# Taking a subtraction off GpSimd, moving a double turn, and an output product in fp16 halves

## The chip, the cores and the metric

The program runs on one core of a Trainium2 chip. The metric is the device time of one execution in microseconds. The program is one launch of a two-layer network; the change touches three consecutive stages of its second layer.

## The reference

The stages that matter are the first half of layer 1. In words, with `x` of 2 x 48 x 48 x 384 (4608 tokens, 2304 per image):

```
x2   = x1 + gate0*yd[expert0] + gate1*yd[expert1]        # end of the layer before
xn   = layernorm(x2)                                     # over 384 channels
z, xBC, dt = split(xn @ W_in)                            # 768 | 800 | 12
xBC  = silu(depthwise_conv3x3(xBC) + b_conv)             # 768 x | 16 B | 16 C
y    = chunked_scan(xBC, dt, A)  + x * D                 # 12 heads of 64
y    = layernorm(y) * gamma + beta
y    = y * silu(z)
x3   = x2 + y @ W_out                                    # 768 -> 384
```

All arrays are float32. A product of two float32 matrices can be made from three products of float16 parts: each operand is split into a high half (its float16 rounding) and a low half (what is left), and high x high, high x low and low x high are added in PSUM. The kernel does that already in several stages.

## The kernel before

The program is a list of stages. Each stage has its own tiles and semaphores, writes its results to DRAM, and ends in a barrier; every engine has an order of instructions written out by hand, and waits on semaphores. There is no planner: what an engine does next is the next line of its program.

**`mamba_gate` (L1536).** Twelve groups of 384 tokens (three tiles of 128). GpSimd gathers, for each tile, two rows of the layer before by an indirect DMA (L1684, six per group, issued two groups ahead). VectorE adds them to x, and takes mean and variance (L1608 to L1625). GpSimd takes the root (L1695). VectorE normalises (L1628). TensorE transposes nine blocks into one PSUM tile `pt` (L1648). ScalarE copies `pt` to `xt` (float32, L1713), then `xt` to the high half `xh` (L1715) and to the stage's result for the convolution (L1717). GpSimd subtracts `xh` from `xt` for the low half `xl` (L1699), as the last step of its turn: root, six gathers, subtraction. TensorE then makes z and dt from the halves, 54 matmuls per group (L1661), whose results ScalarE turns into `sz` (L1724). TensorE's order is: products of group g, transposes of group g+2. The transposes wait until `pt` has been copied once.

**`mamba_conv` (L1751).** Seven tiles of 128 channels. Six of them are done for each image by itself, which gives twelve turns; the seventh holds the 32 channels of B and C, both images together, and is the thirteenth and last turn. A turn projects six column groups of 384 positions with float32 matmuls (`project`, L1825), ScalarE copies them into a padded image, TensorE makes one of the nine taps (L1836), VectorE five (L1866), ScalarE three (L1887), GpSimd adds the latter (L1805), and ScalarE applies silu (L1895). A turn is split into two halves. TensorE's order is: two column groups of the next turn, second half's tap of this turn, four column groups of the next turn, first half's tap of the next turn. The last turn projects both images, with twice the matmuls; its two sets of weights go into the two weight buffers, so the second is loaded only when the turn before no longer needs that buffer (SP, L1785). SP stores a turn's result after its second half (L1788).

**`mamba_scan` (L1928).** Thirty-six turns; each takes 64 tokens of each image as one tile of 128. All operands are float32. The order of one turn t on each engine:

- TensorE: product of the state (L2086) and within the chunk (L2099) for t+1, update of the state (L2110), transposes of the next x (L2059), transposes of the gated y of turn t (L2122), decays of t+2 (L2076), output product of turn t with `wo` (L2129, six matmuls in two passes each) into the PSUM tile `py`.
- VectorE: add of turn t-1 (L2347), gate of turn t (L2331, L2335, L2339), outputs of t+1 (L2306 to L2327), and for t+2 `xdt` (L2287), `gm` (L2290) and the masked product `m` (L2294).
- ScalarE: copies of x (L2170), copy of the transposed y (L2209), root (L2200), exponentials of the decays (L2193), and the spread (L2188).
- GpSimd: `xde` (L2249) and `xd1` (L2240), started by `xdt`.
- SP: all loads and stores of the scan.

`py` serves in turn for the within-chunk product, the transposed y and the output product. The within-chunk product of a turn waits until the output product before it has been added to x (`added`).

Of the kernel before, what the change touches and what calls it, by code (L numbers as in the profile page):

```python
# [1535 lines left out]
def mamba_gate(nc, c, w, x1, yd, gate, yat, x2, xn_ch, sz, dt_raw):  # L1536
# [3 lines left out]
    with Stage(nc, "g") as s:  # L1540
# [6 lines left out]
        xt = [s.sb(f"xt{u}", [P, DC, G]) for u in range(2)]  # L1547
# [8 lines left out]
        (loaded, root_set, var_ready, rstd_ready, normed, steps, turned, copied, z_ready, gated, high_ready, low_ready, w_split, held, kept, act_held,  # L1556
         dt_out, summed, sum_steps, sp_held) = (s.sem(x) for x in "loaded root_set var_ready rstd_ready normed steps turned copied z_ready gated high_ready "
                    "low_ready w_split held kept act_held dt_out summed sum_steps sp_held".split())
# [28 lines left out]
        def _(dve):  # L1587
# [9 lines left out]
            def norm(g, i, u):  # L1597
# [27 lines left out]
                nc.vector.tensor_scalar(var[:, :], mv[:, :, 1], 1e-6, None, ALU.add).then_inc(var_ready, 1)  # L1625
                dve.wait_ge(rstd_ready, g + 1)
# [3 lines left out]

            norm(0, 0, 0)
            norm(1, 0, 1)
            with dve.Fori(0, NG // 2 - 1) as i:
                for u in range(2):
                    norm(i * 2 + u + 2, i + 1, u)

        @block.tensor
        def _(pe):
# [36 lines left out]
        def _(pool):  # L1675
            pool.sem_inc(low_ready, CREDIT)
# [13 lines left out]
            for g in range(NG):  # L1690
# [7 lines left out]
                pool.wait_ge(high_ready, g + 1)  # L1698
                nc.gpsimd.tensor_tensor(xl[u][:, :, :], xt[u][:, :, :], xh[u][:, :, :], ALU.subtract).then_inc(low_ready, 1)  # L1699

        @block.scalar
        def _(act):
            act.sem_inc(copied, CREDIT)
            act.sem_inc(kept, CREDIT)
# [4 lines left out]
            def copy(g, i, u):  # L1709
                act.wait_ge(turned, ready(g))  # L1710
                act.wait_ge(low_ready, free(g))
                act.wait_ge(kept, free(g))
# [35 lines left out]
CT = -(-CONV // P)  # L1748


def mamba_conv(nc, c, w, xn, xbc, dt_raw, dt_ch):  # L1751
# [3 lines left out]
    with Stage(nc, "v") as s:  # L1755
        wct = [s.sb(f"wct{b}", [P, DC, P]) for b in range(IMAGES)]
# [8 lines left out]
        loaded, dt_moved, zeroed, diag_set, projected, padded, pe_tapped, multiplied, pool_steps, summed, tapped, convolved, active = (s.sem(x) for x in (  # L1765
            "loaded dt_moved zeroed diag_set projected padded pe_tapped multiplied pool_steps summed tapped convolved active".split()))
        block = s.block()
        TURNS = (CT - 1) * IMAGES + 1

        @block.sync  # L1770
        def _(sp):
            for b in range(IMAGES):
                sp.dma_start(wct[b][:, :, :], w["w_x"][0]).then_inc(w_in[b], 16)
# [7 lines left out]
            for turn in range(TURNS):  # L1781
                ct, b = divmod(turn, IMAGES)
                if ct + 1 < CT:
                    sp.wait_ge(projected, (turn + 1) * GI)
                    sp.dma_start(wct[b][:, :, :], w["w_x"][ct + 1 if ct + 2 < CT else ct + 1 + b]).then_inc(w_in[b], 16)  # L1785
                sp.wait_ge(active, 2 * turn + 2)
                if ct < CT - 1:
                    sp.dma_start(xbc[ct, :, b * L:(b + 1) * L], out[b][:, :]).then_inc(stored[b], 16)  # L1788
            for i in range(IMAGES):
                sp.dma_start(xbc[CT - 1, 0:BC, i * L:(i + 1) * L], out[0][i * BC:(i + 1) * BC, :]).then_inc(stored[0], 16)  # L1790
            sp.wait_ge(stored[0], 16 * (CT + 1))
            sp.wait_ge(stored[1], 16 * (CT - 1))
# [18 lines left out]
        def _(pe):  # L1811
            pe.wait_ge(diag_set, 1)

            def project(turn, q):
                ct, b = divmod(turn, IMAGES)
                n = turn * GI + q
                of = (b,) if ct < CT - 1 else range(IMAGES)
                if q == 0:
                    for i in of:
                        pe.wait_ge(w_in[i], ct * 16 + 16)  # L1820
# [3 lines left out]
                for n_term, (i, d) in enumerate(terms):  # L1824
                    ins = nc.tensor.matmul(pi[n % 2][:, 0:G], wct[i][:, d, :], xn[:, d, i * L + q * G:i * L + (q + 1) * G],  # L1825
# [3 lines left out]
            def tap(turn, half):  # L1829
# [3 lines left out]
                for q in range(half * HQ, (half + 1) * HQ):  # L1833
                    for t in PE_TAPS:
                        top, left = q * ROWS + t // 3, t % 3
                        ins = nc.tensor.matmul(acc[:, q, 0:G], diag[:, turn // IMAGES, :], pad[turn % 2][:, top:top + ROWS, left:left + SIDE],  # L1836
# [18 lines left out]
        def _(dve):  # L1855
# [5 lines left out]
            for turn in range(TURNS):  # L1861
                for half in range(2):
                    dve.wait_ge(pe_tapped, turn * 2 + half + 1)
                    into = half_of(acc, half)
                    for t in DVE_TAPS:
                        chain(nc.vector.scalar_tensor_tensor(out=into, in0=window(pad[turn % 2], t, half), scalar=taps[:, turn // IMAGES, t:t + 1],  # L1866
# [5 lines left out]
        def _(act):  # L1872
# [11 lines left out]
            def products(turn, half):  # L1884
                act.wait_ge(padded, turn * GI + (HQ + 1, GI)[half])
                for n, t in enumerate(ACT_TAPS):
                    nc.scalar.activation(half_rows(tmp[turn % 2][:, n, :], half), window(pad[turn % 2], t, half), ACT.Copy,  # L1887
                                         scale=taps[:, turn // IMAGES, t:t + 1]).then_inc(multiplied, 1)

            def silu(turn, half):  # L1890
                ct, b = divmod(turn, IMAGES)
                act.wait_ge(convolved, turn * 2 + half + 1)
                if ct and half == 0:
                    act.wait_ge(stored[b], ct * 16)
# [848 lines left out]
```

## Time and profile before

| | us |
|---|---|
| median of 3 runs (4457.99 to 4459.08) | 4458.3 |
| profiled execution | 4457.63 |
| its span in the trace | 4455.8 |
| TensorE busy, of the span | 3655.3 (82%) |
| VectorE busy | 3168.8 (71%) |
| GpSimd busy | 1965.0 (44%) |
| ScalarE busy | 1848.0 (41%) |
| mean granted clock of TensorE | 0.926 of full |

The shares are means over stages with different limits: three stages of some 170, 270 and 510 us stand next to others that the change does not touch. A stage has to be read by itself: which engine works through its turn without waiting, and what the others wait for.

### The profile page before, as it was taken

How to read it: one execution, taken by the hardware profiler on the slowest of the kernel's cores; microseconds unless marked ns; L12 is line 12 of the kernel's file. 1: busy time of each engine (PE TensorE's matmuls, PEld its weight loads, DVE VectorE, ACT ScalarE, POOL GpSimd, SP SyncE). 2: the span in 40 equal slices, each digit the busy share in tenths (PEclk: the TensorE clock that was granted, in tenths of full speed). 3: DMA queues.
4: the chain of work that ended last, by engine and by line, in shares of the span. 5: the costliest groups of instructions: out<-in, count | busy, mean ns of one | idle time of the engine just before them, and what ended most of it. 6: DMA issues, size and time to landing. Idle time of an engine off the chain costs nothing. (4 is left out here: it accounts for less than half of the span.)

```text
span 4455.8 us, 52649 instructions
## 1 busy us (share of the span) xinstructions
PE 3655.3 (82%) x17886; PEld 2168.4 (49%) x17886; DVE 3168.8 (71%) x3788; ACT 1848.0 (41%) x3116; POOL 1965.0 (44%) x1190
## 2 busy tenths in 40 slices
PE   4677876787678857787868999999978896999968
PEld 3333333334333433334546777777755453666622
DVE  6799969997899879995763333333337595888855
ACT  4544454445544554441222232232315573444433
POOL 4199926996399819991450000000028462222210
PEclk9799988999899979998878999999989997999989
DMA  4176735685377516675877666666648223333321
GB/s 141 44 219 222 210 106 168 216 220 165 94 226 219 145 26 216 219 202 183 294 265 257 228 244 236 235 235 234 244 156 285 90 75 89 87 96 92 88 79 64
DMA packets 357663, 770.02 MB, mean 173 GB/s; under 512 B 107714, under 2 KB 208502, under 8 KB 353974
## 3 DMA queue, kind: packets, MB, share of 16 engines
q1 hardware_dynamic: 336422, 687.68, 49.0%
q0 software_dynamic: 16128, 66.07, 4.1%
q10 hardware_dynamic: 4944, 14.22, 0.8%
q8 instruction: 80, 1.31, 0.1%
q14 instruction: 89, 0.73, 0.1%
HBM read 616.03 MB, written 152.03 MB: 172 GB/s over the span
## 5 line engine op out<-in xcount | busy, mean ns | idle before, releaser
L825 POOL TENSOR_TENSOR c_cb<-c_h,c_cb 128x768 f32<-128x768 f32 x576 | 1027.6, 1812 | 30.6 <-DVE c_h L798 24.8
L719 PE MATMUL c_py<-c_cb,ss2d_ident 128*128 128x512 f32 (+1 forms) x2304 | 874.6, 514 | 5.1 <-POOL c_cb L825 4.8
L719 PEld LDWEIGHTS c_py<-c_cb,ss2d_ident 128*128 128x128 f32 x2304 | 423.5, 198 | 393.3 <-issue 331.6
L798 DVE TENSOR_TENSOR_SCAN c_h<-c_a,c_carry,c_pb 128x768 f32<-128x768 f32 x288 | 509.8, 1797 | 0.0
L1387 PE MATMUL m_ph<-m_xt,m_wt 128*128 128x256 f16 x4212 | 481.2, 273 | 5.7 <-DMA m_wt<-wsp 4.9
L740 ACT ACTIVATE c_a<-ss2d_dt,ss2d_aneg 128x768 f32<-128x768 f32 x432 | 402.5, 933 | 192.8 <-DVE c_h L798 170.3
L705 PE MATMUL c_pb<-ss2d_bc,ss2d_sel 96*64 96x512 bf16 (+3 forms) x1152 | 234.6, 355 | 288.6 <-DVE c_h L798 241.6
L1435 ACT ACTIVATE m_act_out<-m_ph,m_b 128x256 f32<-128x256 f32 x468 | 196.4, 471 | 655.5 <-PE m_ph L1387 655.5
L1401 PE MATMUL m_py<-m_wt,m_hh 128*128 128x384 f16 x1872 | 462.7, 326 | 0.0
L1387 PEld LDWEIGHTS m_ph<-m_xt,m_wt 128*128 128x128 f16 x4212 | 410.1, 98 | 57.4 <-issue 5.2
L1677 POOL MEMSET g_root<- 128x3 f32 x1 | 0.1, 101 | 971.7 <-DVEq L1588 971.7
L815 POOL TENSOR_TENSOR c_bb<-c_bb,ss2d_du 128x768 f32<-128x768 f32 x144 | 261.1, 1813 | 349.0 <-DMA c_bb<-cd 346.3
L785 DVE TENSOR_TENSOR c_pb<-c_pb,ss2d_du 128x768 f32<-128x768 f32 x432 | 406.3, 941 | 10.8 <-PE c_pb L705 10.3
L1521 DVE SCALAR_TENSOR_TENSOR m_yo<-m_py,m_b 128x384 f32<-128x384 f32 x78 | 39.9, 552 | 377.3 <-PE m_py L1401 377.3
L1401 PE MATMUL m_py<-m_wt,m_hl 128*128 128x384 f16 x936 | 305.1, 326 | 0.0
L1512 DVE CAST m_hh<-m_act_out 128x512 f16<-128x512 f32 x234 | 99.9, 427 | 267.6 <-ACT m_act_out L1435 267.6
L705 PEld LDWEIGHTS c_pb<-ss2d_bc,ss2d_sel 96*64 96x64 bf16 (+1 forms) x1152 | 63.9, 106 | 443.6 <-DVE c_h L798 364.1
L746 ACT COPY c_carry<-c_h 128x1 f32<-128x1 f32 x384 | 73.5, 191 | 479.5 <-DVE c_h L798 479.5
L798 DVE TENSOR_TENSOR_SCAN c_h<-c_a,c_pb 128x768 f32<-128x768 f32 x144 | 246.3, 1738 | 0.9 <-ACT c_a L740 0.9
L1401 PEld LDWEIGHTS m_py<-m_wt,m_hh 128*128 128x128 f16 x1872 | 183.2, 98 | 119.0
L406 DVE SCALAR_TENSOR_TENSOR a_acc<-a_pad,ss2d_taps,a_acc 128x1152 f32<-128x1152 f32 x120 | 170.7, 1422 | 74.3 <-PE a_acc L370 70.8
L1866 DVE SCALAR_TENSOR_TENSOR v_acc<-v_pad,v_taps,v_acc 128x1152 f32<-128x1152 f32 x130 | 184.9, 1422 | 40.2 <-PE v_acc L1836 36.5
(320 smaller groups left out, 6671.4 us busy)
## 6 DMA issues: line engine op xcount, KB each, us to landing
m_wt<-wsp SPq DMA_DIRECT2D x78, 2304.0 KB, 8.6
c_cb<-cd SPq DMA_DIRECT2D x384, 384.0 KB, 4.2
c_cb<-cd SPq DMA_DIRECT2D x384, 192.0 KB, 4.0
c_bb<-cd SPq DMA_DIRECT2D x96, 384.0 KB, 5.0
xs<-a_zero SPq DMA_DIRECT2D x75, 384.0 KB, 4.6
c_bb<-cd SPq DMA_DIRECT2D x96, 192.0 KB, 4.4
o_wc<-in_wm POOLq DMA_DIRECT2D x24, 768.0 KB, 10.0
wsp<-o_ws POOLq DMA_DIRECT2D x24, 768.0 KB, 7.7
```

What stands on the lines that cost most here:

```text
L406: chain(nc.vector.scalar_tensor_tensor(out=into, in0=window(pad[ct % 2], t, half), scalar=taps[:, ct, t:t + 1], in1=into, op0=ALU.mult, op ...
L705: ins = nc.tensor.matmul(pb[m % BBUFS][first:last, top:end], sel[:, n, first:last], bc[:, b, at + top:at + end], start=True, stop=True)
L719: ins = nc.tensor.matmul(py[:, top:end], ident[:, :], cb[m % CBUFS][:, top:end], start=False, stop=n == NS - 1)
L740: nc.scalar.activation(rate(m), cols(dt, m), ACT.Exp, scale=aneg[:, ct, n:n + 1]).then_inc(a_ready, 1)
L785: nc.vector.tensor_tensor(pb[m % BBUFS][:, 0:SEG], pb[m % BBUFS][:, 0:SEG], cols(du, m), ALU.mult).then_inc(fed, 1)
L798: nc.vector.tensor_tensor_scan(h[m % HBUFS][:, :], rate(m), source, carry[:, n:n + 1] if seg else 0.0, ALU.mult, ALU.add).then_inc(scanned, 1)
L815: nc.gpsimd.tensor_tensor(bb[turn % 2][:, :], bb[turn % 2][:, :], cols(du, m), ALU.mult).then_inc(pool_fed, 1)
L825: nc.gpsimd.tensor_tensor(cb[m % CBUFS][:, :], h[m % HBUFS][:, :], cb[m % CBUFS][:, :], ALU.mult).then_inc(weighed, 1)
L1387: ins = nc.tensor.matmul(ph[jj % 2][:, j % 2, 0:MG], wt[u][:, d, a, j * P:(j + 1) * P], xt[u][:, b, d, :], start=n == 0, stop=n == len(ter ...
L1401: ins = nc.tensor.matmul(py[:, t, 0:D], h[:, j, t * P:(t + 1) * P], wt[u][:, DC + j // 4, a, j % 4 * D:(j % 4 + 1) * D], start=j == 0 and ...
L1435: ins = nc.scalar.activation(act_out[jj % 2][:, j, :], ph[jj % 2][:, j, 0:MG], ACT.Gelu, scale=1.0 / W_SCALE, bias=b1[u][:, at:at + 1])
L1866: chain(nc.vector.scalar_tensor_tensor(out=into, in0=window(pad[turn % 2], t, half), scalar=taps[:, turn // IMAGES, t:t + 1], in1=into, op ...
```

## The change

In `mamba_gate`, ScalarE copies `pt` directly into `xh` and into the stage's result; the float32 tile `xt` is gone. The low half is made by VectorE, out of PSUM, between the variance and the normalisation of the next group. The transposes wait for the low half of the group before.

In `mamba_conv`, the turn that serves both images moves from the thirteenth place to the seventh (`MIDDLE = 6`). A third weight buffer holds its second set of weights, loaded at the start. The last turn is now an ordinary one.

In `mamba_scan`, the output product takes three products of float16 halves: `yth`, written by ScalarE's copy, `ytl`, subtracted by VectorE out of PSUM between `gm` and `m`, and `woh` and `wol`, split once at the start by VectorE, multiplied by 64. Twelve matmuls run before the wait for the low half, six behind it. The sum goes into the third bank of `pd` instead of `py`, and VectorE's add divides by 64 as it reads it.

```diff
 # mamba_gate, VectorE
+                if split is not None:
+                    low(split, 1 - u)
                 dve.wait_ge(rstd_ready, g + 1)
...
+            def low(g, u):
+                dve.wait_ge(high_ready, g + 1)
+                nc.vector.tensor_tensor(xl[u][:, :, :], pt[:, :, 0:G], xh[u][:, :, :], ALU.subtract).then_inc(low_ready, 1)
 # mamba_gate, TensorE
-                pe.wait_ge(copied, g + CREDIT)
+                pe.wait_ge(low_ready, g + CREDIT)
 # mamba_gate, GpSimd
-                pool.wait_ge(high_ready, g + 1)
-                nc.gpsimd.tensor_tensor(xl[u][:, :, :], xt[u][:, :, :], xh[u][:, :, :], ALU.subtract).then_inc(low_ready, 1)
 # mamba_gate, ScalarE
-                nc.scalar.copy(xt[u][:, :, :], pt[:, :, 0:G]).then_inc(copied, 1)
-                act.wait_ge(copied, ready(g))
-                nc.scalar.copy(xh[u][:, :, :], xt[u][:, :, :]).then_inc(high_ready, 1)
+                nc.scalar.copy(xh[u][:, :, :], pt[:, :, 0:G])
                 settle(act, act_held)
-                nc.scalar.copy(xn_ch[:, :, bass.ds(g * G, G)], xt[u][:, :, :]).then_inc(kept, 1)
+                nc.scalar.copy(xn_ch[:, :, bass.ds(g * G, G)], pt[:, :, 0:G]).then_inc(high_ready, 1)
 # mamba_conv
+        order = [(ct, (b,)) for ct in range(CT - 1) for b in range(IMAGES)]
+        order.insert(MIDDLE, (CT - 1, tuple(range(IMAGES))))
+        TURNS = len(order)
...
+            sp.dma_start(wct[IMAGES][:, :, :], w["w_x"][CT]).then_inc(second_in, 16)
 # mamba_scan, TensorE
-                    pe.wait_ge(added, t - 1)
+                    pe.wait_ge(yt_low, t - 1)
...
             def product(t):
                 b = t % IMAGES
-                pe.wait_ge(yt_copied, t + 1)
+                pe.wait_ge(yt_high, t + 1)
+                if t:
+                    pe.wait_ge(added, t)
+                else:
+                    pe.wait_ge(es_ready, 3)
                 for j in range(SLOTS):
-                    ins = nc.tensor.matmul(py[:, 0, 0:D], yts[b][:, j, :], wo[:, j, :], start=j == 0, stop=j == SLOTS - 1)
+                    nc.tensor.matmul(pd[:, 2, 0:D], yth[b][:, j, :], woh[:, j, :], start=j == 0, stop=False)
+                    nc.tensor.matmul(pd[:, 2, 0:D], yth[b][:, j, :], wol[:, j, :], start=False, stop=False)
+                pe.wait_ge(yt_low, t + 1)
+                for j in range(SLOTS):
+                    ins = nc.tensor.matmul(pd[:, 2, 0:D], ytl[b][:, j, :], woh[:, j, :], start=False, stop=j == SLOTS - 1)
                 ins.then_inc(out_ready, 1)
 # mamba_scan, VectorE
-            def weights(t):
+            def weights(t, then):
...
                 nc.vector.tensor_tensor(gm[:, :], px[:, 1, D:BANK], upto[:, :], ALU.mult).then_inc(gm_ready, 1)
+                if then:
+                    then(t - 2)
...
+            def low(t):
+                b = t % IMAGES
+                dve.wait_ge(yt_high, t + 1)
+                nc.vector.tensor_tensor(ytl[b][:, :, :].rearrange("p (a j) l -> p a (j l)", a=2), py[:, :, 0:D],
+                                        yth[b][:, :, :].rearrange("p (a j) l -> p a (j l)", a=2), ALU.subtract).then_inc(yt_low, 1)
+
+            def split_weights():
+                dve.wait_ge(wo_in, 16)
+                nc.vector.tensor_scalar(woh[:, :, :], wo[:, :, :], W_SCALE, None, ALU.mult).then_inc(w_halves, 1)
+                nc.vector.tensor_scalar(wo[:, :, :], wo[:, :, :], W_SCALE, None, ALU.mult).then_inc(w_halves, 1)
+                dve.wait_ge(w_halves, 2)
+                nc.vector.tensor_tensor(wol[:, :, :], wo[:, :, :], woh[:, :, :], ALU.subtract).then_inc(w_halves, 1)
```

## Rows read from the trace of the kernel before

**Rows 1.** Busy time by stretch: PE, PEld, DVE, ACT, POOL, clock, DMA share, GB/s.
```profile
3392.00:3457.00 65.00, 58.87 (x369) 35.78 (x367) 51.52 (x96) 38.49 (x55) 49.30 (x41) 1.00 0.84 299
...
3806.00:4240.00 434.00, 434.00 (x2111) 282.60 (x2111) 376.36 (x567) 185.82 (x583) 107.24 (x66) 1.00 0.37 92
```

**Rows 2.** Order of time, gate, one turn: start us, us, engine, line, operation, [idle before].
```profile
3386.23 2.69 DVE L1625 TENSOR_SCALAR g_var<-g_mv 128x3 f32<-128x3 f32 x1
...
3389.01 0.89 POOL L1695 TENSOR_TENSOR g_rstd<-g_var,g_root 128x3 f32<-128x3 f32 x1
...
3391.25 1.20 PE L1648 MATMUL g_pt<-g_ident,g_xn 128*128 128x128 f32 x9 [1.35 <-DVE g_xn L1628]
...
3397.98 2.38 POOL L1699 TENSOR_TENSOR g_xl<-g_xt,g_xh 128x1152 f16<-128x1152 f32 x1
...
3400.47 0.88 POOL L1695 TENSOR_TENSOR g_rstd<-g_var,g_root 128x3 f32<-128x3 f32 x1
```

**Rows 3.** Order of time, convolution: an ordinary turn's tap and projection, and the last turn.
```profile
3536.92 2.17 PE L1836 MATMUL v_acc<-v_pad,v_diag 128*128 128x384 f32 x6 [1.48 <-ACT v_out L1895]
...
3544.74 7.90 PE L1825 MATMUL v_pi<-l_xn,v_wct 128*128 128x384 f32 x24
...
3714.82 7.25 DVE L1866 SCALAR_TENSOR_TENSOR v_acc<-v_pad,v_taps,v_acc 128x1152 f32<-128x1152 f32 x5 [12.22 <-PE v_acc L1836]
...
3732.23 7.25 DVE L1866 SCALAR_TENSOR_TENSOR v_acc<-v_pad,v_taps,v_acc 128x1152 f32<-128x1152 f32 x5 [8.77 <-PE v_acc L1836]
```

**Rows 4.** Order of time, VectorE: weight splitting, the scan's first gate, first and last add.
```profile
3318.09 1.38 DVE L1591 TENSOR_SCALAR g_wh<-g_wz 128x2340 f16<-128x2340 f32 x1 [9.29 <-DMA g_wz<-in_w_z]
...
3320.80 2.60 DVE L1594 TENSOR_TENSOR g_wl<-g_wz,g_wh 128x2340 f16<-128x2340 f32 x1
...
3791.27 1.89 DVE L2331 SCALAR_TENSOR_TENSOR s_y<-s_y,s_mv,s_gamma 128x768 f32<-128x768 f32 x1
...
3806.22 0.56 DVE L2347 TENSOR_TENSOR s_xo<-s_py,s_xin 128x384 f32<-128x384 f32 x1 [1.15 <-PE s_py L2129]
...
4234.89 0.56 DVE L2347 TENSOR_TENSOR s_xo<-s_py,s_xin 128x384 f32<-128x384 f32 x1 [1.15 <-PE s_py L2129]
```

**Rows 5.** Groups by line, scan, 3806 to 4240: count, busy us, mean ns, idle before.
```profile
L2294 DVE TENSOR_TENSOR s_m<-s_pd,s_gm 128x768 f32<-128x768 f32 x66 | 60.1, 953 | 13.6 <-ACT s_pd L2193 13.6
...
L2331 DVE SCALAR_TENSOR_TENSOR s_y<-s_y,s_mv,s_gamma 128x768 f32<-128x768 f32 x34 | 34.3, 1008 | 0.0
...
L2347 DVE TENSOR_TENSOR s_xo<-s_py,s_xin 128x384 f32<-128x384 f32 x34 | 19.0, 558 | 39.1 <-PE s_py L2129 39.1
```

**Rows 6.** Order of time, gate, TensorE: first products; first and last of two final groups.
```profile
3347.56 1.17 PE L1661 MATMUL g_pz<-g_wh,g_xh 128*128 128x384 f16 x3
...
3458.89 0.65 PE L1661 MATMUL g_pz<-g_wh,g_xh 128*128 128x384 f16 x3
...
3476.21 0.67 PE L1661 MATMUL g_pz<-g_wl,g_xh 128*128 128x396 f16 x3
```

**Rows 7.** DMA issues of the convolution: count, KB each, median us to landing.
```profile
xbc<-v_out SPq DMA_DIRECT2D x12, 1152.0 KB, 4.6
...
xbc<-v_out SPq DMA_DIRECT2D x2, 288.0 KB, 3.3
```

**Rows 8.** Order of time, one turn of the scan.
```profile
3956.93 0.80 ACT L2209 COPY s_yts<-s_py 128x768 f32<-128x768 f32 x1
...
3957.56 0.95 DVE L2287 TENSOR_TENSOR s_xdt<-s_xs,s_da 128x768 f32<-128x768 f32 x1
...
3958.03 4.03 PE L2129 MATMUL s_py<-s_wo,s_yts 128*128 128x384 f32 x12
...
3959.12 1.82 DVE L2294 TENSOR_TENSOR s_m<-s_pd,s_gm 128x768 f32<-128x768 f32 x2 [0.41 <-ACT s_pd L2193]
...
3960.02 1.81 POOL L2240 TENSOR_TENSOR s_xd<-s_xs,s_d 128x768 f32<-128x768 f32 x1
...
3963.47 2.89 PE L2099 MATMUL s_py<-s_xdt,s_m 128*128 128x64 f32 x24
```

More of the change, by code:

```diff
@@ L1781, in _ @@
             for turn in range(TURNS):
-                ct, b = divmod(turn, IMAGES)
-                if ct + 1 < CT:
+                ct, of = order[turn]
+                v = turn % IMAGES
+                if turn + IMAGES < TURNS:
                     sp.wait_ge(projected, (turn + 1) * GI)
-                    sp.dma_start(wct[b][:, :, :], w["w_x"][ct + 1 if ct + 2 < CT else ct + 1 + b]).then_inc(w_in[b], 16)
+                    sp.dma_start(wct[v][:, :, :], w["w_x"][tile_at[turn + IMAGES]]).then_inc(w_in[v], 16)
                 sp.wait_ge(active, 2 * turn + 2)
[L1787 to L1792, printed above, removed]
+                for i in of:
+                    rows = slice(0, P) if len(of) == 1 else slice(i * BC, (i + 1) * BC)
+                    sp.dma_start(xbc[ct, 0:rows.stop - rows.start, i * L:(i + 1) * L], out[v][rows, :]).then_inc(stored[v], 16)
+            for v in range(IMAGES):
+                sp.wait_ge(stored[v], 16 * sum(writes[v::IMAGES]))
         @block.gpsimd
@@ L1814, in project @@
             def project(turn, q):
-                ct, b = divmod(turn, IMAGES)
+                ct, of = order[turn]
+                v = turn % IMAGES
                 n = turn * GI + q
-                of = (b,) if ct < CT - 1 else range(IMAGES)
                 if q == 0:
-                    for i in of:
-                        pe.wait_ge(w_in[i], ct * 16 + 16)
+                    pe.wait_ge(w_in[v], turn // IMAGES * 16 + 16)
+                    if len(of) > 1:
+                        pe.wait_ge(second_in, 16)
                 if n >= 2:
@@ L1865, in _ @@
                     for t in DVE_TAPS:
-                        chain(nc.vector.scalar_tensor_tensor(out=into, in0=window(pad[turn % 2], t, half), scalar=taps[:, turn // IMAGES, t:t + 1],
+                        chain(nc.vector.scalar_tensor_tensor(out=into, in0=window(pad[turn % 2], t, half), scalar=taps[:, tile_at[turn], t:t + 1],
                                                              in1=into, op0=ALU.mult, op1=ALU.add))
@@ L1887, in products @@
                     nc.scalar.activation(half_rows(tmp[turn % 2][:, n, :], half), window(pad[turn % 2], t, half), ACT.Copy,
[L1888 removed]
+                                         scale=taps[:, tile_at[turn], t:t + 1]).then_inc(multiplied, 1)
             def silu(turn, half):
[L1891 removed]
+                ct, v = tile_at[turn], turn % IMAGES
                 act.wait_ge(convolved, turn * 2 + half + 1)
[L1893 to L1895 removed]
+                if turn >= IMAGES and half == 0:
+                    act.wait_ge(stored[v], sum(writes[v:turn:IMAGES]) * 16)
+                nc.scalar.activation(half_rows(out[v][:, :], half), half_of(acc, half), ACT.Silu, bias=bias[:, ct:ct + 1]).then_inc(active, 1)
             for q in range(HQ + 1):
@@ L2356, in _ @@
                 if t + 2 < TURNS:
-                    weights(t + 2)
+                    weights(t + 2, low if t >= 0 else None)
+                elif t >= 0:
+                    low(t)
+                if t == -1:
+                    split_weights()
             add(TURNS - 1)
```

55 lines of the change are left out of this document (29 added, 26 removed).

## The prediction

> **What bounds the kernel now.** The change touches three consecutive stages: `mamba_gate` (3310 to 3483 us of the span), `mamba_conv` (to 3755) and `mamba_scan` (to 4263). I read them one by one, first the table of stretches, then the order of time within one turn, since a stage is bound by whichever engine never waits in its turn.
>
> In the middle of the gate, TensorE is 91% busy and VectorE 79% [rows 1], so neither looks like the limit by itself. The order of time tells who is: GpSimd takes 11.46 us from one root to the next (3389.01 to 3400.47), filled with the root, six gathers and 2.38 us for the low half of x, and it has no wait beyond its issue gaps. TensorE waits 1.35 us per turn for x normalised, which waits for that root. VectorE's variance, three numbers per partition, lasts 2.69 us: it ends when GpSimd's subtraction ends [rows 2]. So GpSimd is the bound.
>
> In the convolution VectorE goes from half to half without a wait, while TensorE waits 1.48 us per turn. Only the last turn, which serves both images and so has twice the projection, breaks this: VectorE stands 12.22 and then 8.77 us [rows 3].
>
> In the scan TensorE is busy 434.00 of 434.00 us at granted clock 1.00 [rows 1]. The turn is (4234.89 - 3806.22)/33 = 12.99 us [rows 4]. VectorE waits 39.1/34 = 1.15 us for the output product and 13.6/33 = 0.41 us for the exponentials [rows 5], so it needs 12.99 - 1.56 = 11.43 us of its own: the second engine is close behind.
>
> **The gate, part by part.** GpSimd loses its subtraction: 3400.47 - 3397.98 = 2.49 us, leaving 8.97 us per turn [rows 2]. ScalarE's three copies per turn become two, one of them now straight from PSUM into fp16; I cost that at nothing, since ScalarE is busy 38.5 of 65 us [rows 1]. VectorE gains the subtraction out of PSUM, 128x1152. The trace has no such form; the nearest row reads PSUM and SBUF at 953 ns for 768 elements [rows 5], hence 953 x 1152/768 = 1.43 us as an estimate. Bounds: 1.28 (an fp16 subtraction within SBUF over 2340 elements took 2.60 [rows 4]) and GpSimd's 2.38. VectorE's 51.5/65 x 11.46 = 9.1 us per turn loses the stretched variance (about 2.5) and gains 1.4: 8.0 us. So TensorE is next. Its products ran 108 matmuls from 3458.89 to 3476.88 without a wait [rows 6], 0.1666 us each, 9.0 us for the 54 of a group; the nine transposes take 1.20 [rows 2], 1.1 with their overlap. The turn goes from 11.46 to 10.1 us.
> The new wait is on TensorE: the transposes of a group now wait for the low half of the group before, since both copies and the subtraction read the single PSUM tile. That is ready 1.2 + 2.3 + 1.4 = 5 us after the transposes began, while TensorE is in a 9.0 us group of products: hidden. On VectorE the subtraction waits for ScalarE behind the variance, and only x normalised stands behind it; it lies beside the root (0.89 us).
> Stage: products ran 3347.56 to 3476.88, 129.3 us [rows 6]. After: 12 x 9.0 + 10 x 1.1 + 0.9 for the first group, which starts at the lower clock (1.17 us for three matmuls instead of 0.65), = 119.9, so 9.4 gained. The start gains 1.7: the variance of group 1 is held like the one of [rows 2], some 2.2 us, less 0.5 that the subtraction adds beside the root. **Gate: 11.1 us.** Bounds: the DMA share is 0.84 now [rows 1]; 0.84 x 11.46 = 9.6 us of transfers per turn must fit into 10.1. If that fails the gain is 5; if everything fits, 12.
>
> **The convolution.** The double turn moves from last to seventh of thirteen; its second set of weights has a buffer of its own and is loaded at the start (one more DMA on SP, ahead of the moves of dt, whose landing nothing near waits for). At the end the 12.22 + 8.77 = 21.0 us go. In the middle TensorE projects both images, twice the passes for all six column groups: four groups are 7.90 us [rows 3], two 4.0, so the extra is 4.0 + 7.9, less the 1.48 us that it waits there anyway: 10.4 us, late on VectorE and not made up later, since VectorE and the TensorE-ScalarE loop both fill the turn. The stage's last store becomes 1152 KB, landing in 4.6 us, instead of two of 288 KB in 3.3 [rows 7]: about 1.2 back. **Convolution: 21.0 - 10.4 - 1.2 = 9.4 us.** Bounds: 5 (VectorE starved a little more) to 12.
>
> **The scan.** Removed: six fp32 matmuls of two passes, 4.03 us per turn [rows 8]. Added: eighteen fp16 ones of 384 columns; at 0.1666 us they take 3.0. TensorE's turn falls to 12.0 us. ScalarE's copy writes fp16 instead of fp32, same length. VectorE gains the low half, 128x768 out of PSUM and fp16. No row has it: below, 0.85 (by the same 2.60 for 2340); the nearest row is 0.953 [rows 5]; above, GpSimd's 2.38 for 1152 [rows 2], 1.59 for 768. I take 0.92, a little under the nearest row, because independent operations overlap at their ends: VectorE's turn is 11.43 + 0.92 = 12.35 us and VectorE becomes the bound.
> The new waits: the low half waits for ScalarE's copy, which ended at 3957.73, while the operation in front of it ended at 3959.12 - 0.41 = 3958.71, so nothing. Queued behind it is the masked product m, 0.92 us later, and TensorE's within-chunk products wait for m. They had 2.5 us of slack (m ended 3960.94, they began 3963.47 [rows 8]); of that 0.92 goes to the delay and 1.0 to the shorter product. TensorE's last six matmuls wait for the low half; the first twelve, 2.0 us from 3958.03, cover that. The add then finds its product ready and the 1.15 us wait vanishes.
> One more thing limits that turn. When the first gate operation of the scan came while GpSimd was multiplying, it lasted 1.89 us instead of 1.008 [rows 4, 5]. GpSimd's two products end 3960.02 + 1.81 - 3957.56 = 4.27 us after VectorE starts xdt [rows 8]; the new order brings VectorE to that operation after 1.15 + 0.92 + 1.82 + 0.5 = 4.4 us, so it comes just clear, and no turn much under 12.3 is to be had. The Trainium skill has this as a rule in SBUF — State Buffer, "Who interferes with whom": a VectorE operation with two SBUF inputs and a GpSimd one that reads SBUF exclude each other for their whole length. By the row and by the rule the sum is the same as long as VectorE comes second; where it comes first, rival (c).
> Sum: (12.99 - 12.35) x 33 = 21.1 us. The start adds the splitting of the output weights on VectorE, 1.38 + 1.38 + 2.60 = 5.4 us [rows 4] by the same operations on a tile 1.5% wider, ahead of the first gate; 0.88 us of it lies where the first gate operation is held now (1.89 us instead of 1.008 [rows 4, 5]), and part in VectorE's wait at the first product: I take 3. The end gains 1.0, the last product's difference. **Scan: 21.1 - 3 + 1 = 19.1 us.** Bounds: 12.2 us per turn (gain 25) to 13.0 (none).
>
> Total 11.1 + 9.4 + 19.1 = 39.6 us. The profiled execution took 4457.63 (span 4455.8), 0.7 under the median of 4458.3, so the forecast is 4418.
>
> **Rivals.**
> (a) DMA holds the gate: gain 5 there, 4424. For it: share 0.84. Against: the gathers wait on GpSimd today.
> (b) The low half costs 1.6 us as GpSimd's rate would have it: the scan's turn is 13.0, its start still loses 3 us, and the time is 4440. Against: L2294 at 953 ns reads PSUM too [rows 5].
> (c) VectorE reaches the gate while GpSimd still multiplies, and stands. The margin is 0.1 us; if GpSimd starts or runs 0.35 us later than in [rows 8], the turn is 12.6 and the time 4426. Against: GpSimd starts both products on VectorE's own signal.
> (d) Slower: the low half is on the path at a price x per turn, by its own length or by a wait for ScalarE's copy. The turn is 11.43 + x; the whole breaks even where 33 (x - 1.56) = 18.5, x = 2.1. At x = 2.5 the time is 4470. For it: VectorE is nearly full and serial. Against: every PSUM row of that width is under 1 us.
> (e) TensorE, no longer busy without a gap, falls to 1.2 GHz in part of the scan. A turn's 12.0 us become 24; one turn in ten costs 3.3 x 11.7 = 39 us and the time is 4457. Against: in the gate it was busy 91% at granted clock 1.00 [rows 1]; in the new scan it would be 97%.
>
> **How the numbers follow.** Forecast 0.74 (4409 to 4428 holds it, with (a) and (c) partly inside); (a) 0.08, (b) 0.06, (c) 0.05, (d) 0.04, (e) 0.03. The range 4406 to 4436 leaves out (b), (d), (e) and the ends, under 2 in 10. About 0.2% (9 us) is what a measurement of this kernel can tell from no change. Faster: 0.93, all of the first four; same: 0.02, part of (e); slower: 0.05.
>
> **What would show it.** Gate: no GpSimd subtraction, variance near 0.2 us, root to root 10.1 us, TensorE without a wait. Convolution: one VectorE wait of about 10 us in the seventh turn, none at the end. Scan: turn 12.35, VectorE with no wait for the output product, TensorE with a short one, low half near 0.95 us. A scan turn of 12.99 or more, or a VectorE wait of 20 us in the middle of the convolution, would prove it wrong.

## The result, and the profile after

The changed kernel took 4401.0 us, the median of four runs (4398.68 to 4402.84), and the kernel before 4458.15; the ratio is 0.9871, with a 95% interval of 0.9856 to 0.9885. So it is faster by 57 us, where 40 were forecast, and it lies 5 us under the range. The profiled execution took 4402.84 us, its span is 4401.1.

The table goes through the program by the trace: from the last add ahead of the gate to the convolution's first tap on VectorE, from there to the scan's first memset, and from that to the first statistics of the last stage. The first two columns are the two profiled executions that the prediction and this section compare. The last three are means over four profiled executions of either kernel; these include the two, and the others were made later (experiments).

| us | before | after | gain | mean before | mean after | mean gain | forecast |
|---|---|---|---|---|---|---|---|
| all ahead of the gate | 3307.8 | 3302.2 | 5.6 | 3304.5 | 3307.0 | -2.6 | 0 |
| gate | 196.95 | 187.81 | 9.1 | 197.6 | 186.55 | 11.1 | 11.1 |
| convolution | 251.19 | 239.95 | 11.2 | 250.4 | 239.9 | 10.5 | 9.4 |
| scan | 512.14 | 486.48 | 25.7 | 512.6 | 484.55 | 28.1 | 19.1 |
| - start, to the first add | 50.30 | 55.59 | -5.3 | 50.8 | 53.8 | -3.0 | -3 |
| - 33 turns | 428.67 | 399.61 | 29.1 | 428.7 | 399.6 | 29.1 | 21.1 |
| - end | 33.17 | 31.28 | 1.9 | 33.1 | 31.15 | 2.0 | 1 |
| last stage | 187.74 | 184.69 | 3.05 | 187.65 | 184.7 | 3.0 | 0 |
| span | 4455.8 | 4401.1 | 54.7 | 4452.75 | 4402.7 | 50.0 | 39.6 |

The gate, one turn of the kernel after, in order of time (start, length, engine, line, operation, idle time before it); it answers to [rows 2]:

```profile
3372.85 0.17 DVE L1624 TENSOR_SCALAR g_var<-g_mv 128x3 f32<-128x3 f32 x1
3372.93 1.35 DVE L1634 TENSOR_TENSOR g_xl<-g_pt,g_xh 128x1152 f16<-128x1152 f32 x1
3373.67 0.88 POOL L1701 TENSOR_TENSOR g_rstd<-g_var,g_root 128x3 f32<-128x3 f32 x1
...
3379.12 1.15 PE L1655 MATMUL g_pt<-g_ident,g_xn 128*128 128x128 f32 x9
...
3385.72 0.88 POOL L1701 TENSOR_TENSOR g_rstd<-g_var,g_root 128x3 f32<-128x3 f32 x1 [3.17 <-DVE g_var L1624]
...
3389.02 1.14 PE L1655 MATMUL g_pt<-g_ident,g_xn 128*128 128x128 f32 x9
```

The subtraction stands on VectorE and lasts 1.35 us, the variance is back at 0.17 us from 2.69, and GpSimd now waits for it. TensorE has no wait ahead of its transposes, which come 9.90 us apart. Its stage table, 50 us in the middle of the gate, and the same of the scan (columns as in [rows 1]):

```profile
3350.00:3400.00 50.00, 50.00 (x322) 31.89 (x321) 36.56 (x81) 27.02 (x44) 34.38 (x34) 1.00 0.96 329
```
```profile
3798.00:4184.00 386.00, 386.00 (x2205) 250.81 (x2204) 380.45 (x575) 179.54 (x566) 102.42 (x65) 1.00 0.41 99
```

In the gate TensorE is busy throughout this stretch, and the DMA share is 0.96 (0.80 in the 50 us behind it; it was 0.84). In the scan VectorE is 380.45 of 386 us busy, and TensorE shows no wait either; which of the two sets the turn is left to the experiments. One turn of VectorE there, in order of time; it answers to [rows 8]:

```profile
3878.75 0.95 DVE L2305 TENSOR_TENSOR s_xdt<-s_xs,s_da 128x768 f32<-128x768 f32 x1
3879.62 0.28 DVE L2308 TENSOR_TENSOR s_gm<-s_px,s_upto 128x128 f32<-128x128 f32 x1
3879.82 0.95 DVE L2373 TENSOR_TENSOR s_ytl<-s_py,s_yth 128x768 f16<-128x768 f32 x1
3880.68 1.81 DVE L2314 TENSOR_TENSOR s_m<-s_pd,s_gm 128x768 f32<-128x768 f32 x2
3882.41 0.55 DVE L2367 SCALAR_TENSOR_TENSOR s_xo<-s_pd,s_xin 128x384 f32<-128x384 f32 x1
3882.87 1.01 DVE L2351 SCALAR_TENSOR_TENSOR s_y<-s_y,s_mv,s_gamma 128x768 f32<-128x768 f32 x1
...
3894.52 0.55 DVE L2367 SCALAR_TENSOR_TENSOR s_xo<-s_pd,s_xin 128x384 f32<-128x384 f32 x1
```

From add to add it is 12.11 us. No operation has a wait, and each starts a little before the recorded end of the one in front (the low half ends at 3880.77, m starts at 3880.68). The groups of that stretch answer to [rows 5] (count, busy time, mean ns, idle time before):

```profile
L2314 DVE TENSOR_TENSOR s_m<-s_pd,s_gm 128x768 f32<-128x768 f32 x63 | 57.2, 949 | 0.0
...
L2351 DVE SCALAR_TENSOR_TENSOR s_y<-s_y,s_mv,s_gamma 128x768 f32<-128x768 f32 x32 | 32.4, 1011 | 0.0
...
L2373 DVE TENSOR_TENSOR s_ytl<-s_py,s_yth 128x768 f16<-128x768 f32 x32 | 30.3, 948 | 0.0
...
L2367 DVE SCALAR_TENSOR_TENSOR s_xo<-s_pd,s_xin 128x384 f32<-128x384 f32 x32 | 17.6, 550 | 0.0
```

The waits of 39.1 and 13.6 us for the output product and the exponentials are gone, and the low half lasts 0.948 us.

In the convolution VectorE's waits stand in the middle now, in the order of time of VectorE, and answer to [rows 3]:

```profile
3585.67 7.26 DVE L1874 SCALAR_TENSOR_TENSOR v_acc<-v_pad,v_taps,v_acc 128x1152 f32<-128x1152 f32 x5 [1.02 <-PE v_acc L1844]
...
3603.08 7.25 DVE L1874 SCALAR_TENSOR_TENSOR v_acc<-v_pad,v_taps,v_acc 128x1152 f32<-128x1152 f32 x5 [8.76 <-PE v_acc L1844]
```

### The profile page after: what moved, and what is told of

Read it like the earlier page. It is cut to its first block and busy times, and to the rows that moved or that the text cites. A ratio compares the mean times of both kernels' runs of the same rounds, so it can differ in the third digit from the quotient of the medians.

```text
span 4401.1 us, 53142 instructions
## 1 busy us (share of the span) xinstructions
PE 3606.9 (82%) x18102; PEld 2144.4 (49%) x18102; DVE 3195.7 (73%) x3839; ACT 1833.7 (42%) x3104; POOL 1932.9 (44%) x1178
```

## Experiments

**The three parts, each alone, and the whole again.** The kernel before takes the hunks of one function at a time:

```diff
 # e1: mamba_gate alone; e2: mamba_conv alone; e3: mamba_scan alone; e4: all three
-def mamba_gate(...)   # before
+def mamba_gate(...)   # after
```

The gate: 

> The kernel before with the gate's part alone. Theory U (the 54.7 us between the two profiled executions are 46.0 us of the three changed stages, and 8.7 us of unchanged stages whose TensorE clock falls differently in each execution): 9.1 us faster, ratio 0.998, the gate from the last add ahead of it to the first tap of the convolution 187.8 us instead of 197.0; the start of the gate lies anywhere between 3302 and 3308 us. Theory S (a changed program also shortens the unchanged stages ahead of it, by some 5.6 us, and those behind it by 3): 14 to 18 us faster, the gate starting near 3302 again.

The convolution: 

> The kernel before with the convolution's part alone. Theory U: 11.2 us faster, ratio 0.9975; the convolution from its first tap on VectorE to the first operation of the scan 240 us instead of 251.2; the start of the gate anywhere between 3302 and 3308 us. Theory S: 16 to 20 us faster, the gate starting near 3302.

The scan: 

> The kernel before with the scan's part alone. Theory U: 25.7 us faster, ratio 0.9942; turn 12.11 us as in the whole change, the start 5.3 us longer. Theory S: 31 to 34 us faster. A rival within the scan: its turn owes something to the other two parts (what they leave in DMA queues or in the order of x); then the turn is between 12.11 and 12.99 us here.

All: 

> The whole change once more, in the same rounds as its three parts. Theory U: the sum of the three parts, 46 us, give or take 4 for the drift of single executions (4408 to 4416 where before is at 4458), the gate starting anywhere between 3302 and 3308 us. Theory S: 57 us again, well over the sum of the parts if each part is as the profile of its stage says, the gate starting near 3302.

Measured together, beside 4457.8 us for the kernel before: gate 4446.98 (ratio 0.997, 0.9961 to 0.9979), convolution 4445.12 (0.9975, 0.9965 to 0.9985), scan 4425.86 (0.9934, 0.992 to 0.9947), all 4403.53 (0.9878, 0.9862 to 0.9893). The gains are 10.8, 12.7 and 31.9 us, together 55.4, and 54.3 for all: within the 4 us or so that each interval leaves, the parts add up, and nothing shows that one leans on another. Their own stages show 11.6, 11.3 and 27.35 us in the traces (turn 12.106 us in the scan alone). The gate started at 3307.6, 3308.6, 3303.7 and 3305.5 us, so theory S, with a start near 3302 whatever is changed, fell in this. Its other half, 3 us behind the changed stages, did not: the last stage took 184.4 to 184.6 us in three of the four, and 187.5 with the convolution alone, and the scan's 31.9 us lie in its 31 to 34. The time of e4 lies outside the 4408 to 4416 of theory U as well; where some 5 us come from was left open.

**The double turn last, with the third buffer.**

```diff
-MIDDLE = 6
+MIDDLE = 12
```

> The whole change, but with the double turn back in the last place (MIDDLE = 12); its second set of weights keeps the third buffer and is loaded at the start. Theory buffer (of the 21.0 us of waits in the last turn before, some 11 were the landing of the second weights, which SP could load only when the turn before had done with their buffer, and the move itself gains nothing): the convolution is 240 us long as in the whole change (239.9), VectorE waits about 1 and 8.8 us in the last turn, and the time stays within 3 us of the whole change. Theory move, which the prediction's sum took for granted (21.0 at the end against 10.4 in the middle): the convolution is 250 us long and the time 10 us above the whole change, near 4413.

4403.36 us (ratio 0.9884, 0.9867 to 0.99), convolution 239.99 us. VectorE's waits from 3640 us to the next stage, of this kernel (engine, line, waited for; total us, times, longest):

```profile
DVE v_acc L1874 <- PE v_acc L1844: 9.8, 2, 8.8
```

In the last place, too, the turn costs 9.8 us. So with the buffer the move is worth nothing here; the move without the buffer was not run. The kernel before shows what the buffer takes away, in the orders of time of SyncE and of TensorE:

```profile
3697.05 0.33 SPq L1788 DMA_DIRECT2D xbc<-v_out  x1
3697.42 0.43 SPq L1785 DMA_DIRECT2D v_wct<-in_w_x  x1
```
```profile
3682.35 7.90 PE L1825 MATMUL v_pi<-l_xn,v_wct 128*128 128x384 f32 x24
...
3702.18 10.67 PE L1825 MATMUL v_pi<-l_xn,v_wct 128*128 128x384 f32 x24 [8.27 <-issue]
```

The second weights are requested at 3697.42 and TensorE, idle for 8.27 us, starts at 3702.18: 4.76 us later, where the median landing time of these loads is 4.7 us. Then the product takes 10.67 us instead of the 7.90 of [rows 3], at a mean granted clock of 0.75. The buffer itself was not what held the load back: the last products that read it ended at 3682.35 + 7.90 = 3690.25, 7.2 us before the request. By the program SyncE stood before the store of the turn before (L1788, at 3697.05), which comes first in its order and waits for that turn's result. Whether the load ahead of that store would gain nearly as much without a third buffer was not run.

**The low half twice.**

```diff
 def low(t):  # VectorE
     dve.wait_ge(yt_high, t + 1)
+    nc.vector.tensor_tensor(spare[...], py[:, :, 0:D], yth[b][...], ALU.subtract)
     nc.vector.tensor_tensor(ytl[b][...], py[:, :, 0:D], yth[b][...], ALU.subtract).then_inc(yt_low, 1)
```

> The whole change, with the subtraction of the low half done twice in the scan, the first time into a tile that nothing reads. Theory VectorE (VectorE alone sets the scan's turn of 12.11 us, and each operation of it costs its distance from start to start): the turn is 12.11 + 0.87 = 12.98 us and the time 29 us over the whole change, near 4432. Rival: TensorE or the chain through the masked product sets the turn; then the extra operation costs between nothing and half of that (turn 12.1 to 12.5).

4435.49 us (0.9953, 0.9937 to 0.997); turn 12.97 us, 0.86 more. All of it goes into the turn, so VectorE sets it, and an operation recorded at 0.948 us costs 0.86.

**Without the low half.**

```diff
-    nc.vector.tensor_tensor(ytl[b][...], py[:, :, 0:D], yth[b][...], ALU.subtract).then_inc(yt_low, 1)
+    dve.sem_inc(yt_low, 1)
 # TensorE: the six products with ytl are left away
```

> The whole change without the low half of y: no subtraction and no third set of six products in the scan (this part of the output product is left out). Theory VectorE: the turn falls by 0.86 us to 11.25, 28 us less in all (near 4375); if the masked product then waits for ScalarE's exponentials, which end some 0.3 us later than VectorE would come, 11.6 (near 4386). Theory lock (VectorE's first gate operation cannot run while GpSimd multiplies; the prediction's reason that no turn much under 12.3 is to be had): the gate would come 0.9 us before GpSimd's two products end, and is held; it lasts about 1.9 us instead of 1.01 and the turn stays at 12.1.

4398.5 us (0.9873, 0.9855 to 0.9891), and the turn is 12.06 us (12.11 with the low half): of the 0.86 us that VectorE no longer works, all but 0.05 is lost again. The order of time, VectorE and GpSimd:

```profile
3962.05 0.95 DVE L2302 TENSOR_TENSOR s_xdt<-s_xs,s_da 128x768 f32<-128x768 f32 x1
...
3963.50 1.82 DVE L2311 TENSOR_TENSOR s_m<-s_pd,s_gm 128x768 f32<-128x768 f32 x2 [0.30 <-ACT s_pd L2208]
...
3964.51 1.81 POOL L2255 TENSOR_TENSOR s_xd<-s_xs,s_d 128x768 f32<-128x768 f32 x1
...
3965.24 0.55 DVE L2364 SCALAR_TENSOR_TENSOR s_xo<-s_pd,s_xin 128x384 f32<-128x384 f32 x1
...
3965.70 1.43 DVE L2348 SCALAR_TENSOR_TENSOR s_y<-s_y,s_mv,s_gamma 128x768 f32<-128x768 f32 x1
```

The gate operation (L2348) starts while GpSimd's second product has 0.62 us to go, and lasts 1.43 us instead of 1.01; m and the add, which read PSUM, run at full speed beside GpSimd. Both theories had a share: m waits 0.30 us for the exponentials, and the gate is held, if for 0.42 us only.

One of the 33 turns, and one in the next experiment, lasts 13.7 us, and the times by stretch (columns as in [rows 1]) show the granted clock at 0.50 in it; in the 11.6 us ahead of it TensorE was busy for 10.90, at 1.00:

```profile
3880.00:3891.60 11.60, 10.90 (x63) 7.07 (x62) 11.13 (x17) 5.23 (x17) 2.78 (x3) 1.00 0.45 105
3896.00:3900.00 4.00, 4.00 (x10) 1.71 (x9) 3.96 (x7) 0.00 (x0) 0.00 (x0) 0.50 0.39 103
```

This is what rival (e) of the prediction feared, at a price of 1.7 us here and 2.1 in the next experiment. In the four profiles of the whole change no turn is longer than 12.12 us.

**Without GpSimd's second product as well.**

```diff
 def skip(t):  # GpSimd
-    nc.gpsimd.tensor_tensor(xd1[b][:, :], xs[b][:, :], d1[:, :], ALU.mult).then_inc(xd_ready, 1)
+    if t < IMAGES:
+        nc.gpsimd.tensor_tensor(xd1[b][:, :], xs[b][:, :], d1[:, :], ALU.mult).then_inc(xd_ready, 1)
+    else:
+        pool.sem_inc(xd_ready, 1)
```

> The scan without the low half of y (as in the run without it) and, from the third turn on, without GpSimd's second product, x times D (both are left out of the result). Theory lock (without the low half VectorE's first gate operation lasts 1.43 us instead of 1.01 because it waits for GpSimd's second product, and the turn of 12.05 us is set by that): the gate operation lasts 1.01 us, and the turn falls to 11.6 us, 11.25 and the 0.30 that the masked product waits for the exponentials. Rival: TensorE or the exponentials hold that turn, the gate operation being long only because it has time; then the turn stays at 12.05 and a wait appears elsewhere.

The turn is 11.63 us, and in the order of time the gate operation is back at its length:

```profile
3949.62 0.28 DVE L2308 TENSOR_TENSOR s_gm<-s_px,s_upto 128x128 f32<-128x128 f32 x1
3950.21 1.82 DVE L2314 TENSOR_TENSOR s_m<-s_pd,s_gm 128x768 f32<-128x768 f32 x2 [0.30 <-ACT s_pd L2208]
3951.95 0.55 DVE L2367 SCALAR_TENSOR_TENSOR s_xo<-s_pd,s_xin 128x384 f32<-128x384 f32 x1
3952.41 1.01 DVE L2351 SCALAR_TENSOR_TENSOR s_y<-s_y,s_mv,s_gamma 128x768 f32<-128x768 f32 x1
```

12.06 - 11.63 = 0.43, the 0.42 by which the gate was held. So GpSimd's product sets a floor to the turn, and it is shown by taking it away. The Trainium skill's rule in SBUF — State Buffer, "Who interferes with whom" (a VectorE instruction with two SBUF inputs contends with a GpSimd one that reads SBUF, one with at most one SBUF input does not, outside the modes that take both ports) agrees with these rows. A single SBUF input is no safeguard by itself: the variance of [rows 2] and the first piece of the weights below have one, and were held.

**The weights split early.**

```diff
 # SyncE: the load of wo stands ahead of the loads of z
 def outputs(t, then=None):  # VectorE; called with split_weights at t == 0
     ...  # y = px * es
+    if then:
+        then()
     dve.wait_ge(weighed, t + 1)
     dve.wait_ge(ydiag, t + 1)
```

> The whole change, with the output weights loaded ahead of the loads of z and split during VectorE's wait for the first within-chunk product (4.75 us) instead of behind the first masked product. Theory start (the split of 6.1 us stands on the path of the scan's start, and this is the whole of the 5.3 us that the start lost): the first add comes 3 to 5 us earlier and the time falls to some 4397 to 4400. Rival: something else holds the start, such as TensorE's first products at the lower clock or the landing of z; then the first add stays where it is, within 1 us.

4399.18 us (0.9875, 0.9858 to 0.9891), which the interval does not tell apart from the whole change; the first add comes 50.82 us into the stage instead of 51.4 to 55.6 in the four profiles of the whole change. The split as it was, and early, in the orders of time of the two kernels:

```profile
3765.43 1.81 POOL L2258 TENSOR_TENSOR s_xd<-s_xs,s_d 128x768 f32<-128x768 f32 x1
3766.17 2.29 DVE L2378 TENSOR_SCALAR s_woh<-s_wo 128x2304 f16<-128x2304 f32 x1
3768.38 1.35 DVE L2379 TENSOR_SCALAR s_wo<-s_wo 128x2304 f32<-128x2304 f32 x1
3769.76 2.56 DVE L2381 TENSOR_TENSOR s_wol<-s_wo,s_woh 128x2304 f16<-128x2304 f32 x1
```
```profile
3751.77 1.36 DVE L2380 TENSOR_SCALAR s_woh<-s_wo 128x2304 f16<-128x2304 f32 x1 [0.38 <-DMA s_wo<-in_w_out]
...
3756.91 0.95 DVE L2334 TENSOR_TENSOR s_y<-s_y,s_py 128x768 f32<-128x768 f32 x1
```

The first piece starts beside GpSimd's product at the old place and lasts 2.29 us; it takes 1.36 at the new one, where the split lies in a wait that was there anyway. Against the 50.8 us of before, the start's loss is gone in this profile.

**A further step.** The early split, and VectorE's copy of the variance left away:

```diff
 # VectorE
-                dve.wait_ge(moments, 3 * t + 3)
-                nc.vector.tensor_copy(lnv[b][:, 0:1], mv[b][:, 1:2]).then_inc(var_ready, 1)
 # ScalarE
...
-                act.wait_ge(var_ready, t + 1)
+                act.wait_ge(moments, 3 * t + 3)
...
-                nc.scalar.activation(lnv[b][:, 1:2], lnv[b][:, 0:1], ACT.Ln, ...
+                nc.scalar.activation(lnv[b][:, 1:2], mv[b][:, 1:2], ACT.Ln, ...
```

> The whole change, the weights split during the wait for the first within-chunk product, and VectorE's copy of the variance left away: ScalarE takes the logarithm straight from VectorE's mean and variance. Theory VectorE: the copy's removal shortens the turn by 0.07 to 0.25 us (its distance from start to start is 0.07, and the wait of the operation behind it 0.24), as it lies outside the stretch that GpSimd's products fill; TensorE's own 11.96 us set the lower bound, so the turn is 11.96 to 12.04 and the whole 2 to 5 us faster than with the early split alone, near 4395. Rival lock: the stretch from the products' start to the gate sets the turn; then it stays at 12.1.

4392.62 us (0.9852, 0.9831 to 0.9874), with the lowest median of all versions; the turn is 12.045 us, 0.06 under that of the early split alone (2.0 us in 33 turns). That is theory VectorE, at the upper end of its range, and not the 12.1 of the rival. From the groups of its scan, one is no longer free of waits:

```profile
L2367 DVE SCALAR_TENSOR_TENSOR s_xo<-s_pd,s_xin 128x384 f32<-128x384 f32 x29 | 16.2, 557 | 2.0
```

The add stands 1.89 us off m instead of 1.73, with 2.0 us of idle time in 29 turns for which the trace names no releaser; by the program the add waits there for the output product, so TensorE is probably the bound again. The interval overlaps that of the whole change, so the times do not show it to be faster; in its one profile the scan is 478.9 us long, where the four profiles of the whole change have 482.5 to 486.5.

**The unchanged stages.** The kernel before again, and with more text in TensorE's program:

```diff
 def product(t):  # e10, TensorE, behind the six matmuls of the output product
...
+    for j in range(2 * SLOTS):
+        nc.tensor.matmul(pd[:, 2, 0:32], ident[:, :], ident[:, 0:32], start=True, stop=True)
```

> The kernel before itself, profiled once more. In the ten profiled executions so far the gate starts between 3300.4 and 3308.6 us though nothing ahead of it differs. One unchanged stretch of layer 0 (from the first operation of the second pass of its scan to the third pass's first tap, some 360 us) takes 361.3 to 361.8 us in the three programs without the scan's part and 357.8 to 358.8 in the seven with it. Theory program: it depends on the program text, and this run shows 361.3 to 361.8 again, and the gate starts near 3308. Theory chance: 357.8 to 361.8, the gate anywhere between 3300 and 3309.

> The kernel before with twelve small matmuls (32 columns) behind each output product of the scan, into a bank that nothing reads: TensorE's program becomes longer there, and nothing ahead of the scan changes. The scan itself takes 1 to 2 us more per turn. Theory text: any such change of the program's length moves the clock's low stretches in the unchanged stages, and the stretch of layer 0 takes near 358 us. Theory scan's part: only what the scan's part itself brings does it, and the stretch takes 361.3 to 361.8 as before. Theory chance: either.

Before again: 4457.78 us (ratio 1.0003, 0.9992 to 1.0014). In its trace the gate starts at 3300.5 us and the stretch of layer 0 takes 358.2: theory program fell. More text: 4684.48 us (1.048 to 1.0535), with mostly 20.4 us a turn instead of 12.99, far over the 1 to 2 us more that were expected, for a reason told below; the stretch took 360.3 us, which says nothing.

Two more profiles of either kernel, unchanged:

```diff
 # e13, e15: the kernel before; e14, e16: the kernel after; no edit
```

> The kernel before, a third profile. Theory chance: the gate starts anywhere from 3300 to 3309 us, and the last stage takes either 184.5 or 187.6 us. Theory follow-on (the end of the scan decides at which clock TensorE enters the last stage): the last stage takes 187.5 to 187.7 us.

> The whole change, a third profile. Theory chance: the gate starts anywhere from 3300 to 3309 us, and the last stage takes either 184.5 or 187.6 us. Theory follow-on: the last stage takes 184.5 to 185.3 us.

> The kernel before, a fourth profile; expected as for its third one: chance, 184.5 or 187.6 us for the last stage; follow-on, 187.5 to 187.7 us.

> The whole change, a fourth profile; expected as for its third one: chance, 184.5 or 187.6 us for the last stage; follow-on, 184.5 to 185.3 us.

The gate starts at 3306.3 and 3303.3 us in the kernel before, at 3308.4 and 3312.0 in the one after. Over four profiles each, the start of the gate ranges from 3300.5 to 3307.8 and from 3302.2 to 3312.0, with the later mean after the change: as far as eight profiles tell, this is chance. The last stage took 187.4 to 187.8 us in four of four before, 184.7 in four of four after: it goes with the program. The orders of time of TensorE at its first long products, before (e13) and after (e14):

```profile
4289.92 2.77 PE L2545 MATMUL f_pot<-f_h,f_pj 128*32 128x384 f32 x4
4292.62 0.82 PE L2534 MATMUL f_ph<-f_xpt,f_fc1p 96*128 96x384 f16 x2
4293.37 2.31 PE L2545 MATMUL f_pot<-f_h,f_pj 128*32 128x384 f32 x4
4295.62 0.50 PE L2534 MATMUL f_ph<-f_xpt,f_fc1p 96*128 96x384 f16 x2
```
```profile
4239.66 2.77 PE L2583 MATMUL f_pot<-f_h,f_pj 128*32 128x384 f32 x4
4242.36 0.51 PE L2572 MATMUL f_ph<-f_xpt,f_fc1p 96*128 96x384 f16 x2
4242.80 1.48 PE L2583 MATMUL f_pot<-f_h,f_pj 128*32 128x384 f32 x4
```

After the idle time between the stages TensorE starts at the lower of its two clocks in both (2.77 us for four matmuls that take 1.48 later; granted clock 0.51 and 0.50 from its first product to the end of that stretch), and in the kernel before it stays there for one group of products more. That group is 1.1 of the 3.0 us. Another 0.37 us lie ahead of the first product, and the rest comes from one more low stretch later in the stage, four in each profile before against three. So the numbers came as theory follow-on had them, but its reason is not shown: with the gate's part alone and in e10, whose scans have the old output product, the last stage took 184.5 and 184.8 us, and in one run with the fp16 product (e11) 187.2. Why is not settled.

## Why the prediction was wrong

- **The gate was right** in mechanism, and the size came partly by luck: turn 9.90 us where TensorE does not wait (10.1 forecast), products 122.3 us in the first profile and 121.1 in e4 (119.9), gain 11.1 in the mean of four. That is 8.3 us in the products (9.4 forecast), 2.4 ahead of them (1.7) and 0.4 behind them (none). Rival (a), DMA as the bound, came in small part: in the 50 us behind the stretch with a DMA share of 0.96, VectorE waited 7.5 us for gathered rows and 4.5 us for x, and TensorE 3.3 us in all, in three turns.
- **The convolution's sum was near, its account wrong.** 10.4 us in the middle were forecast and 9.8 came, but as two waits of 1.02 and 8.76; the last store of 1152 KB cost nothing (6.44 us from VectorE's last tap to the next stage, 6.49 before). The step "At the end the 12.22 + 8.77 = 21.0 us go" took both waits for the double projection. The first was the landing of the second weights, and e5 shows that the buffer, a detail in the forecast, gives all the gain. So the near sum is in part luck.
- **The step that failed is the scan's turn**: "VectorE's turn is 11.43 + 0.92 = 12.35 us". It measured 12.11, and 0.24 us in 33 turns are 8.0 of the 13 us that are missing in the mean. VectorE was the bound, as said (e6). Its own need was too high by 0.18: I took off the recorded waits, 1.15 and 0.41. But an operation behind a wait starts at the earliest when the one in front has ended, and one without starts earlier. From the start of m to that of the add it was 2.97 us before (1.82 and the wait of 1.15) and is 1.73; from gm to the operation behind it 0.69 or 0.70 and 0.20 (rows below and [rows 8]). That takes off 1.24 + 0.50 = 1.74 us, not 1.56, and 12.99 - 1.74 + 0.86 = 12.11. The other 0.06 is the low half, 0.86 from start to start where I took 0.92. The same 12.99 - 1.74 = 11.25 us gives e11's turn: there m starts 0.59 us behind gm instead of 0.20, and 11.25 + 0.39 = 11.64 (11.63 measured). The rows of before, in the turn of [rows 8]:

```profile
3958.43 0.28 DVE L2290 TENSOR_TENSOR s_gm<-s_px,s_upto 128x128 f32<-128x128 f32 x1
...
3962.09 0.56 DVE L2347 TENSOR_TENSOR s_xo<-s_py,s_xin 128x384 f32<-128x384 f32 x1 [1.15 <-PE s_py L2129]
```

- **"No turn much under 12.3 is to be had" named a limit that is there, 0.25 too high**, as e7's 12.06 shows. In the new order the gate starts 4.12 us after xdt, not 4.4, and 0.15 before GpSimd's recorded end, yet it lasts 1.01 us. e7 puts the hold's end at 4.07 us behind xdt's start, so the two operations exclude each other up to some 0.2 us before GpSimd's recorded end (4.27), and not for their whole recorded length. Rival (c) thus missed by 0.05 us a turn, and the low half costs almost nothing in this order: it fills time that VectorE would otherwise stand, for the exponentials (0.39) and for GpSimd's products (0.42).
- **Start and end** were -3 and +1, and are -3.0 and +2.0 in the mean. The start varies by 3 to 4 us from one profile to the next, so its agreement is not sharp.
- **Rival (b) and (d)**, a dear low half: out, at 0.86. **Rival (e)**: the granted clock stayed at 1.00 in the stretch of the scan above, and TensorE was busy throughout, where the forecast had 97% and a short wait; with less work for TensorE, in e7 and e11, the clock did fall once.
- **What no step had**: the last stage, 3.0 us, put at nothing, and the drift. In the two profiled executions 15 us lie between the forecast gain and the measured one: 8.0 are the turn, 3.05 the last stage, 5.6 drift ahead of the gate, and the rest, with its signs, cancels to -1.6. In the means of four the drift goes the other way (-2.6), and of the 13 us that the stages then give beyond the forecast 8.0 are the turn and 3.0 the last stage. The range held the three stages (46.0 us in the first profile, so 4411.6). With the turn right the forecast is 4410, with the last stage too 4407. The stages give 52.7 us in the mean, the medians 57 and 54; the difference is no larger than the drift, and no run explains it further.
- **A slip that changes nothing**: the scan's bound of 12.2 us per turn is worth 24 us by the forecast's own terms, not 25.

## What to carry to other kernels

Before an engine's own need is worked out, measure start to start, not length and not idle time: a wait that goes gives back its recorded length and the overlap of two neighbours, here 0.09 us more each. Where a stall sits in front of one unusual turn, look first at what it waited for (here a load into a shared buffer, asked for late because a store stood ahead of it) before the turn is moved. And where stages with identical code drift by several us from one execution to the next, a gain of 1% is read stage by stage, over several profiles, and not off two totals.

## What the runs showed of the hardware

- A VectorE operation recorded at 0.948 us costs 0.86 from start to start (e6). This agrees with the Trainium skill, Perfetto Trace Analysis, "Optimizing Scalar/DVE Operations": part of a recorded length is a write acknowledgement that runs beside the next instruction.
- TensorE's clock fell with no idle time in the record. With twelve 32-column matmuls per turn (e10, 2.76 us of them), TensorE is busy 580.00 of 580.00 us and the mean granted clock is 0.78; the columns are those of [rows 1]:

```profile
3820.00:4400.00 580.00, 580.00 (x2563) 416.03 (x2562) 338.31 (x500) 168.19 (x535) 96.87 (x60) 0.78 0.25 62
```

  In 29 of the 36 turns the within-chunk products last 4.7 to 5.4 us (mostly 5.38) instead of 2.89 [rows 8], in the other seven 2.89.
- A VectorE operation on three numbers, 0.17 us long, lasted 2.69 beside GpSimd's subtraction [rows 2] and ended with it, at 3388.9: here the hold was as long as the other engine's rest, not in proportion to the work.
